# A rotary-key step split between VectorE and ScalarE, and the engine orders of the key loop rearranged

### What does this kernel compute?

```python
kv_c = kv @ W_kvc                                   # latent keys, [257, 128]
k_rope = _rope(kv_c @ W_kr, lk)                     # rotary keys, [257, 64]
scores = (q_nope . k_nope + q_rope . k_rope) * scale
scores = where(k_ids in [seg - 8, seg], scores, -1e30)
attn = softmax(scores)
out = (attn @ v).reshape(b, lq, H * HD) @ W_o
```

### Which lines change?

- The shift of the rotary keys (`kps` = `kp` minus its last column) moves from VectorE to ScalarE, as an activation with a bias; VectorE writes the negated last column to `kp_last`.
- TensorE's rotary key product takes the two matmuls on the high part first, after `kvh_s`, and waits for `kvt_s` only before the third.
- TensorE does the latent keys of n+1 ahead of the values of n-2.
- ScalarE does all four exponentials of n-1 first, then the high output of n-3, the key copy, the shift.
- VectorE starts the slot with the latent keys, then total, rotary keys, low output, residual, the first low probabilities, the low rotary keys, the second low probabilities, the weight sum, the masked scores.

```diff
                 def rotary_keys(n):                       # VectorE
                     dve.wait_ge(kr_done, n + 1)
-                    dve.scalar_tensor_tensor(kp[:, 0:LM], KR[:, 0:LM], KR[:, LM:LK], tk[:, 0:LM], ALU.add, ALU.mult)
-                    dve.tensor_tensor(kp[:, LM:LK], KR[:, LM:LK], tk[:, LM:LK], ALU.mult).then_inc(kp_s, 1)
-                    dve.wait_ge(kp_s, 2 * n + 1)
-                    dve.tensor_scalar(kps[:], kp[:], kp[:, LM:LK], None, ALU.subtract).then_inc(kp_s, 1)
+                    dve.scalar_tensor_tensor(kp[:], KR[:, 0:LM], KR[:, LM:LK], tk[:, 0:LM], ALU.add, ALU.mult)
+                    dve.scalar_tensor_tensor(kp_last[:], KR[:, LM:LK], -1.0, tk[:, LM:LK], ALU.mult, ALU.mult).then_inc(kp_s, 1)
...
+                        latent_keys(n, j)
+                        if one:
+                            total(n - 1, 1 - u)
+                        rotary_keys(n)
                         if three:
                             tile, jb = back_tile(t, j)
                             out_low(n - 3, tile, (s // 4 + (0 if j == 3 else 1)) % 2, jb)
-                        latent_keys(n, j)
-                        rotary_keys(n)
                         if j == 2 and not (isinstance(p, int) and t < 2):
                             residual(t - 2, s // 4, 16 * p)
-                        weight_sum(p, n, s)
-                        if one:
-                            total(n - 1, 1 - u)
+                        if two:
+                            probs_low(n - 2, 0)
                         rotary_keys_low(n)
                         if two:
-                            probs_low(n - 2, 0)
                             probs_low(n - 2, 1)
+                        weight_sum(p, n, s)
                         masked_scores(n, u)
...
+                def shifted_keys(n):                      # ScalarE
+                    act.wait_ge(kp_s, n + 1)
+                    act.activation(kps[:], kp[:], ACT.Identity, bias=kp_last[:, 0:1]).then_inc(kps_s, 1)
...
+                        if one:
+                            exps(n - 1, 1 - u, (s - 1) % 8)
                         if three:
                             out_high(n - 3, t if j == 3 else t - 1, (s // 4 + (0 if j == 3 else 1)) % 2, (j + 1) % 4)
-                        if one:
-                            exps(n - 1, 1 - u, (s - 1) % 8, (0, 1))
                         copy_keys(n, j)
-                        if one:
-                            exps(n - 1, 1 - u, (s - 1) % 8, (2, 3))
+                        shifted_keys(n)
                         if two:
                             copy_probs(n - 2, 0)
                         rotary_keys_high(n)
...
                 def rotary_keys(n):                       # TensorE
-                    pe.wait_ge(kvt_s, n + 1)
+                    pe.wait_ge(kvh_s, n + 1)
                     after(pe, krl_s, n)
-                    for i, (a, b) in enumerate(SPLIT):
+                    for i, (a, b) in enumerate(((0, 0), (1, 0), (0, 1))):
+                        if b:
+                            pe.wait_ge(kvt_s, n + 1)
                         last = pe.matmul(KR[:, 0:LK + 1], wkr[:, a, :], kvt[:, b, :], start=(i == 0), stop=(i == 2))
...
                 def fold_keys(n):
-                    pe.wait_ge(kp_s, 2 * n + 2)
-                    pe.matmul(KR[:, 0:LM], fold[:], kps[:, 0:LM], start=True, stop=True).then_inc(fold_s, 1)
+                    pe.wait_ge(kps_s, n + 1)
+                    pe.matmul(KR[:, 0:LM], fold[:], kps[:], start=True, stop=True).then_inc(fold_s, 1)
...
+                        if not (lastp and s == 7):
+                            latent_keys(n + 1, 1 - u)
                         if two:
                             values(n - 2, (s - 2) % 4)
-                        if not (lastp and s == 7):
-                            latent_keys(n + 1, 1 - u)
```

More of the change, by code:

```diff
@@ L523, in key_stage @@
     kvr = sb("kvr", [P, 4, 2, KT, KVC], F32R)
-    kp = sb("kp", [P, LK])
-    kps = sb("kps", [P, LK])
+    kp = sb("kp", [P, LM])
+    kp_last = sb("kp_last", [P, 1])
+    kps = sb("kps", [P, LM])
     krot = sb("krot", [P, LM], F32R)
@@ L556, in key_stage @@
     kv_done, kvh_s, kvt_s = sem("kv_done"), sem("kvt_high"), sem("kvt_ready")
-    kr_done, kp_s, fold_s = sem("kr_done"), sem("kp_rotated_and_shifted"), sem("kp_folded")
+    kr_done, kp_s, kps_s, fold_s = sem("kr_done"), sem("kp_rotated"), sem("kp_shifted"), sem("kp_folded")
     krh_s, krl_s = sem("rotary_keys_high"), sem("rotary_keys_low")
@@ L787, in _ @@
                 pair(PAIRS - 1)
+                total(B - 1, 1)
                 out_low(B - 3, TILES - 1, 1, 1)
-                total(B - 1, 1)
                 probs_low(B - 2, 0)
@@ L814, in queries_high, with exps @@
                     act.copy(qrt[:, u, :], qr_l[:, u, :]).then_inc(qrh_s, 1)
[L816 to L819, removed]
+                def exps(m, u, s):
+                    act.wait_ge(nb_s, m + 1)
+                    for g in range(4):
                         act.activation(pr[:, u, g, :], pr[:, u, g, :], ACT.Exp, bias=nb[:, u, g:g + 1],
                                        scale=XSCALE, accum_out=rsum[:, u, g:g + 1])
-                    if groups[-1] == 3:
-                        act.activation(e_last[:, u, :], nb[:, u, 0:4], ACT.Exp, bias=smask[:, s:s + 1]).then_inc(exp_s, 1)
+                    act.activation(e_last[:, u, :], nb[:, u, 0:4], ACT.Exp, bias=smask[:, s:s + 1]).then_inc(exp_s, 1)
                 def distance(m, p, s):
@@ L887, in _ @@
                 pair(PAIRS - 1)
+                exps(B - 1, 1, 7)
                 out_high(B - 3, TILES - 1, 1, 1)
-                exps(B - 1, 1, 7, (0, 1, 2, 3))
                 copy_probs(B - 2, 0)
```

### What did one profiled run look like?

How to read it: one execution, slowest core, us unless ns; L and a number is a source line. 1 busy time by engine, 2 the same in 40 slices (tenths; PEclk the granted TensorE clock), 3 DMA queues, 4 the chain that set the end, 5 groups by cost and what they waited for, 6 DMA issues and landing times. The chain is left out here.

```text
span 1461.5 us, 26236 instructions
## 1 busy us (share of the span) xinstructions
PE 1362.0 (93%) x8368; PEld 1073.4 (73%) x8386; DVE 1011.6 (69%) x2793; ACT 758.8 (52%) x1602; POOL 707.1 (48%) x562
## 2 busy tenths in 40 slices
PE   7899967899999999999999999699999997799997
PEld 6688856788888888888888887577777775344443
DVE  6633326777777777777777774577777775688885
ACT  3444435676666666666767673222222221466664
POOL 1023346777777777777777772122222221244442
PEclk9999978999999999999999999799999998899999
DMA  7525453334344434443434430711111110000000
GB/s 254 168 115 231 187 220 121 123 124 135 125 136 131 137 124 137 127 132 125 140 124 129 131 110 15 284 42 43 43 43 43 43 44 0 1 22 22 22 22 29
DMA packets 95622, 153.62 MB, mean 105 GB/s; under 512 B 9168, under 2 KB 67408, under 8 KB 93520
## 3 DMA queue, kind: packets, MB, share of 16 engines
q1 hardware_dynamic: 95568, 152.92, 30.8%
HBM read 119.33 MB, written 33.55 MB: 105 GB/s over the span
## 5 line engine op out<-in xcount | busy, mean ns | idle before, releaser
L971 PE MATMUL ps<-wvo,yt 128*128 128x512 f32 x768 | 207.6, 407 | 1.6 <-DVE yt L718 1.6
L650 POOL TENSOR_TENSOR pr<-pr,rinv 128x1024 f32<-128x1024 f32 x64 | 121.2, 1894 | 159.7 <-ACT dist L829 150.8
L971 PEld LDWEIGHTS ps<-wvo,yt 128*128 128x128 f32 x768 | 139.2, 188 | 33.4 <-issue 5.0
L1364 PE MATMUL s_ps<-self_wqkv,s_xnt 128*128 128x512 f32 x576 | 145.8, 407 | 1.6 <-ACT s_xnt L1301 1.5
L634 POOL TENSOR_TENSOR cxs<-cx,cxs 128x1028 fp32r<-128x1028 f32 x64 | 140.4, 2194 | 0.9 <-ACT cxs L807 0.8
L820 ACT ACTIVATE pr<-pr,nb 128x256 f32<-128x256 f32 x256 | 127.5, 502 | 7.2 <-DVE nb L738 7.2
L925 PE MATMUL ps<-kvt,qn 128*128 128x256 f32 x768 | 128.8, 291 | 0.0
L1364 PEld LDWEIGHTS s_ps<-self_wqkv,s_xnt 128*128 128x128 f32 x576 | 109.1, 194 | 26.0 <-ACT self_wqkv L1341 1.9
L1140 POOL TENSOR_TENSOR s_pr<-s_pr,s_rinv 128x512 f32<-128x512 f32 x16 | 16.8, 1050 | 212.6 <-DVE s_rinv L1214 212.6
L904 PEld LDWEIGHTS ps<-cxs,wkvc 128*128 128x128 f32 x768 | 102.6, 192 | 17.9 <-POOL cxs L634 12.2
L904 PE MATMUL ps<-cxs,wkvc 128*128 128x258 f32 x768 | 104.5, 286 | 12.0 <-POOL cxs L634 12.0
(11 more groups left out here) (211 smaller groups left out, 3390.3 us busy)
## 6 DMA issues: line engine op xcount, KB each, us to landing
cx<-in_ctxT SPq DMA_DIRECT2D x64, 514.0 KB, 3.9
qn_d<-qn_st SPq DMA_DIRECT2D x8, 2048.0 KB, 6.3
qn_l<-qn_d SPq DMA_DIRECT2D x128, 128.0 KB, 2.1
qr_l<-qr_d SPq DMA_DIRECT2D x128, 128.0 KB, 2.8
wch<-in_Wffn SPq DMA_DIRECT2D x64, 192.0 KB, 2.8
wraw<-in_Wffn SPq DMA_DIRECT2D x16, 768.0 KB, 4.6
qr_d<-ln_buf SPq DMA_DIRECT2D x16, 512.0 KB, 4.8
ln_buf<-in_x SPq DMA_DIRECT2D x16, 256.0 KB, 4.0
```

What stands on the lines that cost most here:

```text
L650: pool.tensor_tensor(pr[:, u], pr[:, u], rinv[:, u, :].rearrange("p (a b) -> p a b", b=1).to_broadcast([P, 4, LM]), ALU.mult).then_inc(pr_ ...
L971: last = pe.matmul(CB, yt[:, ty, b, k, :], wvo[:, a, head(k), :], start=(k + i == 0), stop=(k == H - 1 and i == 2))
L1364: last = pe.matmul(bank, xnt[:, a, c, :], wqkv[:, b, i, c, :], start=(k + c == 0), stop=(k + c == 2 + DC - 1))
```

### How fast was the old version?

| what | value |
|---|---|
| median time of 3 runs | 1463.86 us (1463.01 to 1466.33) |
| profiled execution: its time / its span | 1463.38 us / 1461.5 us |
| mean granted TensorE clock | 0.974 |
| busy over the span: PE, DVE, ACT, POOL | 93%, 69%, 52%, 48% |
| busy of 300 us within the key loop (500 to 800 us): PE, PEld, DVE, ACT, POOL | 297.25, 258.98, 230.31, 202.45, 226.60 us |
| granted TensorE clock in that stretch | 1.00 |

### What was expected?

The prediction took TensorE to bound the key loop: 35 us of waits saved over 64 slots, less 4 us for late low rotary keys, is 31 us, giving 1433 us, range 1423 to 1450.

### Faster or slower?

The edit cost 4.5% of the run time.

| what | before | after |
|---|---|---|
| median time | 1463.43 us of 4 runs (1461.93 to 1466.33) | 1530.4 us of 4 runs (1528.42 to 1530.88) |
| ratio to before | | 1.0454, 95% interval 1.0439 to 1.047 |
| span of the profiled execution, mean granted clock | 1461.5 us, 0.974 | 1529.1 us, 0.971 |
| time from one `tot` to the next, mean of 63 slots | 10.48 us | 11.53 us |
| DVE busy over the span | 1011.6 us | 1101.0 us |

The kernel became 67 us slower, not 31 us faster. The fourth line comes from the first and last start of the add that writes `tot`: (892.6 - 232.1) / 63 before and (957.8 - 231.3) / 63 after. The 1.05 us more per slot, over 64 slots, make 67 us, so the whole loss lies in the key loop. The granted clock in 500 to 800 us is 1.00 in both.

What follows compares the result with a forecast made beforehand.

Steps and rivals of the forecast that it cites:

- TensorE bounds the loop, and 35 us of its waits can be had: Key loop: TensorE's pipe is hardly ever empty; two weight-load waits, 16.0 us in 300 us, 0.55 us per slot, can go.
- The output product's wait: TensorE's output product: its own wait, 0.36 us in one slot of four, follows the residual and probably stays.
- The wait for the low latent keys goes: TensorE's weight loads: 8.2 us in 300 us, in all 29 slots, should go with latent keys ahead of the values.
- The wait for the shifted keys goes as well: TensorE's weight loads for the shifted rotary keys: 7.8 us in 300 us, in 21 slots, should go.
- The shift takes VectorE 1.38 us: Shift of the rotary keys: 1.38 us on VectorE against 0.52 us on ScalarE, 0.86 us gained, some 0.3 given back.
- The low rotary keys come slightly late, 4 us: Score loads on TensorE: low rotary keys, now behind half the low probabilities, cost 0.07 us per slot, 4 us in all.
- The strongest way to the other side: total and rotary keys stand behind all four exponentials: VectorE and ScalarE chain closes 0.7 us late in each of 64 slots, giving about 1474 us; chance of slower 0.06.

### Why was the prediction wrong?

The main cause of the loss is a four-column addition, `tot = rsum + e_last`, which VectorE now issues between the latent keys and the rotary keys. Both operands lie in SBUF. At that moment GpSimd is in the first of two adjoining operations that read SBUF (1.28 and 2.19 us), and the addition is held until the second ends: 3.18 us in the median instead of 0.15 us. The rotary keys queue behind it, the shift behind those, and TensorE's fold waits 1.48 us a slot. With this addition and the reciprocal behind it moved back to where GpSimd is idle, and nothing else, the kernel took 1438.2 us; with it left in place and one of its operands put into PSUM it took 1427.84 us; with GpSimd's second operation cut to 8 columns of each chunk the changed kernel took 1427.26 us. The changed kernel takes 1530.4 us and the one before 1463 to 1465 us.

Point by point:

- *TensorE bounds the loop, and 35 us of its waits can be had.* Right as to the bound: in the kernel with the operand in PSUM no wait of TensorE is left in 300 us, and it is 36.5 us below the kernel before (1464.37 less 1427.84). That 36.5 lies so close to 35 is in part luck. The output product's wait, 2.5 us in 300 us, was to stay and went too, and the wait for the low latent keys seems to have been worth less than its length: 0.28 us in each of 64 slots make 18 us, but the kernel before with GpSimd's second operation cut still had this wait (8.1 us in 300 us), no other, and was only 8 us slower than the one with the PSUM operand (1435.77 against 1427.84). How much each wait cost was not measured by itself.
- *The wait for the low latent keys goes.* Right; it is missing from the waits of the changed kernel, and from those of the one with the PSUM operand, where nothing else delays TensorE.
- *The wait for the shifted keys goes as well.* This is the step that failed: it went from 7.8 us to 37.0 us in the same 300 us. The forecast compared 1.38 us of shift on VectorE with 0.52 us on ScalarE, and took everything ahead of the shift, the total included, at the lengths it had before. The shift itself did take 0.51 us on ScalarE, but in its new place the total's addition took 3.18 us in the median, and ScalarE waited 1.71 us a slot (42.7 us in 25) for the rotary keys behind it.
- *The shift takes VectorE 1.38 us.* A duration was read as work. The shortest shift of that trace took 0.36 us; with GpSimd's second operation (the low part of the context) cut in the kernel before, all of them did, and that kernel took 1435.77 us. The 1.38 us held the sign of what was to come: a VectorE operation with SBUF operands that ends just behind one of GpSimd's. A five-column VectorE operation that took 3.27 us once and 0.23 us in the median was another sign in the same trace. Moving the shift to ScalarE pays while GpSimd stands in its way: put back on VectorE, in the kernel with the PSUM operand, it lasted 1.51 us and cost 45 us (1472.94 against 1427.84). Unheld, at 0.36 us, it would have ended ahead of ScalarE's; no run took that case with the new orders.
- *The low rotary keys come slightly late, 4 us.* With the operand in PSUM that loss did not appear. With the total moved back to directly ahead of the low rotary keys TensorE's loads that need them came 0.38 us late in each slot, and the kernel was 10 us slower than with the PSUM operand.
- *The strongest way to the other side: total and rotary keys stand behind all four exponentials.* The place was right and the mechanism was not. VectorE waits 0.8 us for the exponentials in the changed kernel, and 0.74 us in the one with the PSUM operand, which took 1427.84 us; there VectorE then waits another 0.91 us for TensorE's rotary product, so the wait for the exponentials costs nothing. The chance of 0.06 for a slower kernel came from asking whether semaphores would be late, and never whether an instruction itself would stretch.

The Trainium skill, page "SBUF — State Buffer", section "Who interferes with whom", states that VectorE shares one pair of SBUF ports with GpSimd, that a VectorE instruction with two SBUF inputs contends with a GpSimd instruction that reads SBUF, and that one with at most one SBUF input does not, outside certain fast modes. The traces agree: the same add took 3.18 us with two SBUF operands and 0.16 us with one. The reciprocal, with its one SBUF input, agrees too: 0.18 us inside the same GpSimd operation. The section also names `tensor_scalar` among the operations that can enter such a mode and then contend; the shift, 0.36 us when GpSimd was free and 1.38 us when not, agrees. By the section "Summary: rules for kernel authors" of the same page of the Trainium skill the later of two such instructions is blocked until the first finishes; here the add stayed blocked through a second GpSimd instruction that began 1.03 us after the add's own start (612.21 against 611.18 us), and the measurement decides. Whether a waiting VectorE instruction can get in between two GpSimd instructions stays open. In the changed kernel the add never did. With the second one cut to 0.25 us it ended 0.02 us behind the first and 0.20 us ahead of the second's end; either it slipped in, or the cut instruction needed SBUF only for a small part of its 0.25 us.

### What carries over to other kernels?

Before a small operation is moved up a queue, look at what GpSimd does at the new moment, and what stands behind the operation; a four-column add held for 3 us costs as much as a large one. Compare minimum and median of a VectorE instruction in the tile view: where they differ several times over, and its ends follow GpSimd's, its length is a wait. Look at the maximum too, as an operation that is held only once shows there alone. The remedy may be another engine (the shift on ScalarE), another moment, or one operand in PSUM.

### What did the runs show of the hardware?

- A held VectorE instruction counts as busy: DVE's busy time rose from 1011.6 to 1101.0 us, and its idle time ahead of the add showed only 0.8 us a slot, for ScalarE. No row of the waits names GpSimd for it.
- The hold goes by what GpSimd has in hand, not by the size of the held operation: 128x4 elements were held 3.0 us beyond their own 0.15 us, and in the kernel before 128x257 elements 1.02 us beyond their 0.36 us. Its end is sharp: 62 of 64 adds of the changed kernel ended 0.01 to 0.03 us behind a GpSimd operation, 62 of 64 shifts of the kernel before 0.15 to 0.17 us behind one.
- With one operand in PSUM the add kept its length beside GpSimd: it took 0.16 us at 602.36 us, inside GpSimd's operation of 602.12 to 603.41 us.
- Not every VectorE operation from SBUF to SBUF is held: the reciprocal took 0.18 us at 602.56 us, inside that same operation, and with the total moved back a reduction of 128x384 elements took 0.55 us inside a GpSimd operation of 1.90 us. The two kinds that were held are additions of two SBUF operands and `tensor_scalar` operations from SBUF to SBUF.
- A `tensor_scalar` from SBUF to SBUF is not always held: in the kernel before, the one of five columns took 0.23 us at 605.03 us, inside GpSimd's mask operation of 604.53 to 605.63 us. What decides it these runs do not show.
